# Channel attention: the scores taken from the Gram matrix of x instead of from q and k

**Profile.** One profiled execution on the slowest core, in us unless ns is written; L12 is line 12 of the kernel. 1 busy time (PEld: TensorE's weight loads), 2 busy tenths in 40 slices (PEclk: granted clock), 3 DMA queues, 4 the chain that ended last, 5 costly groups with the idle time before them and its releaser, 6 DMA issues.

```text
span 1891.0 us, 32035 instructions
## 1 busy us (share of the span) xinstructions
PE 1786.9 (94%) x11024; PEld 1248.7 (66%) x11024; DVE 1441.9 (76%) x4621; ACT 1095.3 (58%) x2526; POOL 268.5 (14%) x417
## 2 busy tenths in 40 slices
PE   7999999559999999999999999999999999879998
PEld 3444444237777778777778787777878877644554
DVE  1153524277888888888888888888878988888997
ACT  1131313236667666676666766666656666667776
POOL 0000000011111111111121211111112121101121
PEclk9999999779999999999999999999999999989999
DMA  6000000111101110110100111011010102210000
GB/s 223 22 1 23 1 0 0 44 37 67 47 25 42 40 35 13 58 35 25 58 23 25 46 36 36 12 59 34 14 46 2 47 24 69 78 57 12 24 26 31
DMA packets 40447, 70.77 MB, mean 37 GB/s; under 512 B 2912, under 2 KB 21856, under 8 KB 39264
## 3 DMA queue, kind: packets, MB, share of 16 engines
q1 hardware_dynamic: 40288, 68.73, 11.1%
HBM read 63.47 MB, written 4.19 MB: 36 GB/s over the span
## 4 chain that ended last, share of the span: by engine, by line
PE 71%; DVE 15%; issue 8%; ACT 3%; POOL 3%; DMA 1%; POOLq 0%; SPq 0%; DVEq 0%; ACTq 0%
PE bank L366 17%; PE bank L422 15%; PE bank L476 10%; PE bank L532 8%; PE bank L571 5%; PE bank L496 4%; PE bank L607 3%; PE bank L482 3%; PE bank L455 3%; PE bank L449 1%; DVE nq L1077 1%; DVE nmx L1183 1%; ACT yb L822 1%; PE bank L540 1%; POOL rsC L1362 1%
## 5 line engine op out<-in xcount | busy, mean ns | idle before, releaser
L834 ACT ACTIVATE pr<-bank,nmx 128x512 f32<-128x512 f32 x256 | 174.8, 691 | 141.9 <-DVE nmx L1183 141.5
L422 PE MATMUL bank<-wqs,XQ 128*128 128x256 f16 x2048 | 248.3, 275 | 4.4 <-DVE x L1107 4.4
L476 PE MATMUL bank<-prT,KV 128*128 128x256 f32 x1024 | 244.6, 382 | 0.1
L532 PE MATMUL bank<-kT,qT 128*128 128x512 f32 x512 | 242.9, 597 | 0.7 <-ACT kT L767 0.7
L422 PEld LDWEIGHTS bank<-wqs,XQ 128*128 128x128 bf16 x2048 | 198.9, 99 | 44.9 <-issue 15.5
L476 PEld LDWEIGHTS bank<-prT,KV 128*128 128x128 f32 x1024 | 191.2, 192 | 52.1 <-issue 22.8
L1328 POOL TENSOR_TENSOR rdev<-gvar,cst 128x7 f32<-128x7 f32 x128 | 193.0, 1508 | 10.0
L822 ACT ACTIVATE yb<-bank,rsT 128x128 bf16<-128x128 f32 x512 | 146.2, 373 | 62.8 <-PE bank L482 62.8
L1326 POOL TENSOR_TENSOR gvar<-mvB,geps 128x7 f32<-128x7 f32 x128 | 28.8, 225 | 1041.6 <-DVE mvB L1067 1034.6
L1183 DVE TENSOR_REDUCE nmx<-bank 128x1 f32<-128x512 f32 x256 | 166.6, 680 | 10.5 <-PE bank L532 7.3
L571 PE MATMUL bank<-identf,pr 128*128 128x128 f32 x1024 | 152.1, 277 | 15.2 <-DVE pr L1087 14.8
(11 more groups left out here) (162 smaller groups left out, 3207.9 us busy)
## 6 DMA issues: line engine op xcount, KB each, us to landing
wst<-in_wcat SPq DMA_DIRECT2D x24, 512.0 KB, 3.9
wpst<-in_wproj SPq DMA_DIRECT2D x8, 1024.0 KB, 5.2
wa<-in_wgu SPq DMA_DIRECT2D x16, 512.0 KB, 3.6
xT<-in_xT SPq DMA_DIRECT2D x4, 1024.0 KB, 5.3
x<-in_x SPq DMA_DIRECT2D x4, 1024.0 KB, 12.2
wkx<-in_wkvx SPq DMA_DIRECT2D x8, 512.0 KB, 4.8
wa<-in_wdn SPq DMA_DIRECT2D x8, 512.0 KB, 3.6
wst<-in_wgu SPq DMA_DIRECT2D x4, 1024.0 KB, 5.1
```

What stands on the lines that cost most here:

```text
L422: ins = mm(dst, XQ[:, b, c, k, j * P:(j + 1) * P], w, start=(k == 0 and m == 0), stop=(k == KT - 1 and m == 1))
L476: mm(OB[:, 0:2 * P], KV[:, n % 2, t, P:2 * P], prT[:, st % 2, t, :, :].rearrange("p h s -> p (h s)"), start=(t == 0), stop=(t == ST - 1))
L532: mm(SB_[h][:], qT[:, h, st * P:(st + 1) * P], kT[:, :], start=True, stop=True).then_inc(s["scores_made"], 1)
L834: act_f(pr[:, h, :], SB_[h][:], ACT.Exp, bias=nmx[:, st, h:h + 1], accum_out=su[:, st, h:h + 1]).then_inc(s["exp_done"], 1)
```

**Old kernel.**

| | before |
|---|---|
| time, median of 3 runs (lowest to highest) | 1898.07 us (1894.26 to 1898.26) |
| profiled execution, its own time | 1892.83 us |
| span of the profile | 1891.0 us |
| TensorE matmuls busy, share of the span | 1786.9 us, 94% |
| VectorE busy | 1441.9 us, 76% |
| ScalarE busy | 1095.3 us, 58% |
| GpSimd busy | 268.5 us, 14% |
| last y matmul of stage A ends at about | 353.6 us |

**Reference program.**

```python
def _L0_attn_ref(x, Wq, Wk, Wv, Wo):          # x: (4, 512, 512) f32, the W: (512, 512) f32
    q = jnp.einsum('bse,ef->bsf', x, Wq)
    k = jnp.einsum('bse,ef->bsf', x, Wk)
    v = jnp.einsum('bse,ef->bsf', x, Wv)
    qT, kT, vT = (jnp.swapaxes(m, 1, 2) for m in (q, k, v))
    attn_scores = jnp.einsum('bes,bfs->bef', qT, kT) / np.sqrt(16)      # q^T k, 512 x 512
    attn_weights = jax.nn.softmax(attn_scores, axis=-1)
    attn_output = jnp.swapaxes(jnp.einsum('bef,bfs->bes', attn_weights, vT), 1, 2)
    return jnp.einsum('bse,ef->bsf', attn_output, Wo)

x = _layernorm(x + _L0_attn_ref(x, Wq, Wk, Wv, Wo))
x = _layernorm(x + _L0_xattn_ref(x, ctx_2048, ...))    # begins with _ln(x), then an fp8 rounding
x = _layernorm(x + _L0_ffn_ref(x, w_gate_up, w_down))
```

**Change tried.** The scores are q^T k = Wq^T (x^T x) Wk. The new stage A computes the upper block triangle of G = x^T x (ten of sixteen blocks of 128 x 128, in rows of 512, 384, 256 and 128 columns), fills the six lower blocks with transposes of the upper ones, then computes T = G Wk and the scores Wq^T T. The products wait for single quarters of their operands where they waited for all. Two quarters of v are computed before T and two after the scores; the order of the banks, of ScalarE's copies and of the loads at the start follows this. x of batch 0 is loaded first, in four pieces with a semaphore each. VectorE's four quant_x calls of the batch before, which stood two ahead of the maxima and two behind the scaling of p, now all stand behind it. Its wait for all of x, and ScalarE's wait for the small inputs ahead of its first copy, are gone from the head of their programs.

```diff
+            for t in range(ST):
+                sp.dma_start(x1[:, t], a["x"][0][t * P:(t + 1) * P, :]).then_inc(x0_loaded[t], 16)
+            sp.dma_start(Wv[:], ktile(a["Wv"])).then_inc(s["w_loadedv"], 16)
             load_xT(0, 0)
+            sp.dma_start(Wk[:], ktile(a["Wk"])).then_inc(s["w_loadedk"], 16)
             sp.dma_start(Wq[:], ktile(a["Wq"])).then_inc(s["w_loadedq"], 16)
-            sp.dma_start(Wk[:], ktile(a["Wk"])).then_inc(s["w_loadedk"], 16)
-            sp.dma_start(Wv[:], ktile(a["Wv"])).then_inc(s["w_loadedv"], 16)
...
+            def turn_g(b, j):
+                for i in range(j):
+                    ins = nc.tensor.transpose(bank[j][:, i * P:(i + 1) * P], gm[:, i, j * P:(j + 1) * P], identf[:])
+                ins.then_inc(s["gA_made"], 1)
...
+                if not first:
+                    pe.wait_ge(s["x_loaded"], 16 * (NB - 1))
+                for i in range(KT):
+                    if not first:
+                        pe.wait_ge(s["yA_added"], ST * b + (i + 1 - ST))
+                    for t in range(ST):
+                        if first and i == 0:
+                            pe.wait_ge(x0_loaded[t], 16)
+                        ins = mm(bank[i][:, i * P:D], x1[:, ST * b + t, i * P:(i + 1) * P], x1[:, ST * b + t, i * P:D],
+                                 start=(t == 0), stop=(t == ST - 1))
...
+                value(0, bank[4])
+                pe.wait_ge(s["gA_out"], KT * b + 3)
+                turn_g(b, 3)
+                value(1, bank[5])
...
+                for i in range(KT):
+                    for k in range(KT):
+                        if i == 0:
+                            pe.wait_ge(s["gA_out"], KT * b + k + 1)
+                        ins = mm(bank[i][:], gm[:, k, i * P:(i + 1) * P], Wk[:, k, :], start=(k == 0), stop=(k == KT - 1))
+                    ins.then_inc(s["tA_made"], 1)
+                if not first:
+                    pe.wait_ge(s["vA_out"], KT * b + 2)
+                    turn_xn(b - 1)
...
-                for i in range(ST):
-                    pe.wait_ge(s["qA_out"], ST * b + i + 1)
-                    product(bank[i][:], lambda k: xT[:, slot, k, i * P:(i + 1) * P], lambda k: Wk[:, k, :]).then_inc(s["kA_made"], 1)
-                pe.wait_ge(s["kA_out"], ST * b + ST)
                 for e in range(KT):
-                    if not first:
-                        pe.wait_ge(s["xA_out"], 4 * (KT * b + (e + 1 - KT)))
-                    product(bank[4 + e][:], lambda t: qm[:, t, e * P:(e + 1) * P], lambda t: kA[:, t, :]).then_inc(s["sA_made"], 1)
...
+                    for i in range(KT):
+                        if e == 0:
+                            pe.wait_ge(s["tA_out"], KT * b + i + 1)
+                        ins = mm(bank[e][:], Wq[:, i, e * P:(e + 1) * P], tA[:, i, :], start=(i == 0), stop=(i == KT - 1))
+                    ins.then_inc(s["sA_made"], 1)
...
                 for i in range(ST):
-                    product(bank[i][:], lambda f: vT[:, f, i * P:(i + 1) * P], lambda f: qm[:, f, :]).then_inc(s["yA_made"], 1)
+                    for f in range(KT):
+                        if i == 0:
+                            pe.wait_ge(s["mA_out"], KT * b + f + 1)
+                        ins = mm(bank[i][:], vT[:, f, i * P:(i + 1) * P], gm[:, f, :], start=(f == 0), stop=(f == KT - 1))
+                    ins.then_inc(s["yA_made"], 1)
...
@@ vector
-            dve.wait_ge(s["x_loaded"], 16 * NB)
             for b in range(NB):
-                if b:
-                    quant_x(b - 1, 0)
-                    quant_x(b - 1, 1)
...
                 if b:
-                    quant_x(b - 1, 2)
-                    quant_x(b - 1, 3)
+                    for k in range(KT):
+                        quant_x(b - 1, k)
```

More of the change, by code:

```diff
@@ L129, in build @@
         xT = sb(stA, "xT", [P, 2, KT, S])
-        qm = sb(stA, "qm", [P, ST, D])
-        kA = sb(stA, "kA", [P, ST, D])
+        gm = sb(stA, "gm", [P, KT, D])
+        tA = sb(stA, "tA", [P, KT, D])
         vT = sb(stA, "vT", [P, KT, S])
@@ L202, in build @@
             rowsc_ready dve_own pool_own
-            qA_made kA_made sA_made vA_made mA_made yA_made xA_turned
-            qA_out kA_out pA_exp vA_out mA_out xA_out
+            gA_made tA_made sA_made vA_made mA_made yA_made xA_turned
+            gA_out tA_out pA_exp vA_out mA_out xA_out
             maxA_ready pA_scaled yA_added varA_ready rstdA_ready xn_ready xq_ready
@@ L218, in build @@
         xt_loaded = [sem(f"xt_loaded{i}") for i in range(2)]
+        x0_loaded = [sem(f"x0_loaded{i}") for i in range(ST)]
         block = ctx.enter_context(nc.Block())
@@ L259, in _ @@
             sp.dma_start(Wo[:], ktile(a["Wo"])).then_inc(s["w_loadedo"], 16)
-            for b in range(NB):
+            for b in range(1, NB):
                 sp.dma_start(x1[:, b * ST:(b + 1) * ST], a["x"][b].rearrange("(t p) n -> p t n", p=P)).then_inc(s["x_loaded"], 16)
@@ L376, in turn_xn, with value @@
                     ins.then_inc(s["xA_turned"], 1)
+            def turn_g(b, j):
+                for i in range(j):
+                    ins = nc.tensor.transpose(bank[j][:, i * P:(i + 1) * P], gm[:, i, j * P:(j + 1) * P], identf[:])
+                ins.then_inc(s["gA_made"], 1)
             def stage_a(b, slot, first):
-                pe.wait_ge(xt_loaded[slot], 16 * (b // 2) + 16)
+                def value(f, dst):
+                    product(dst[:], lambda k: Wv[:, k, f * P:(f + 1) * P], lambda k: xT[:, slot, k, :]).then_inc(s["vA_made"], 1)
+                if not first:
[9 more added lines that the diff above has]
+                    if i == 0:
+                        ins.then_inc(s["gA_made"], 1)
+                    else:
+                        if i < 3:
+                            pe.wait_ge(s["gA_out"], KT * b + i)
+                            turn_g(b, i)
+                if first:
+                    pe.wait_ge(s["w_loadedv"], 16)
+                pe.wait_ge(xt_loaded[slot], 16 * (b // 2) + 16)
+                value(0, bank[4])
+                pe.wait_ge(s["gA_out"], KT * b + 3)
+                turn_g(b, 3)
+                value(1, bank[5])
+                if first:
+                    pe.wait_ge(s["w_loadedk"], 16)
+                for i in range(KT):
[7 more added lines that the diff above has]
+                    turn_xn(b - 1)
@@ L390, in stage_a @@
-                for i in range(ST):
-                    pe.wait_ge(s["qA_out"], ST * b + i + 1)
-                    product(bank[i][:], lambda k: xT[:, slot, k, i * P:(i + 1) * P], lambda k: Wk[:, k, :]).then_inc(s["kA_made"], 1)
-                pe.wait_ge(s["kA_out"], ST * b + ST)
-                for e in range(KT):
-                    if not first:
-                        pe.wait_ge(s["xA_out"], 4 * (KT * b + (e + 1 - KT)))
-                    product(bank[4 + e][:], lambda t: qm[:, t, e * P:(e + 1) * P], lambda t: kA[:, t, :]).then_inc(s["sA_made"], 1)
@@ L398, in stage_a @@
[L398 to L401, removed]
+                for e in range(KT):
+                    for i in range(KT):
[3 more added lines that the diff above has]
+                    ins.then_inc(s["sA_made"], 1)
@@ L402, in stage_a @@
+                for f in (2, 3):
+                    if first:
+                        pe.wait_ge(s["vA_out"], f - 1)
+                    else:
+                        pe.wait_ge(s["xA_out"], 4 * (KT * b + (f - 1 - KT)))
+                    value(f, bank[2 + f])
                 if first:
                     pe.wait_ge(s["w_loadedo"], 16)
-                pe.wait_ge(s["pA_scaled"], KT * b + KT)
                 for f in range(KT):
-                    product(bank[4 + f][:], lambda e: pA[:, e, f * P:(f + 1) * P], lambda e: Wo[:, e, :]).then_inc(s["mA_made"], 1)
@@ L407, in stage_a @@
-                pe.wait_ge(s["vA_out"], KT * b + KT)
-                pe.wait_ge(s["mA_out"], KT * b + KT)
-                for i in range(ST):
-                    product(bank[i][:], lambda f: vT[:, f, i * P:(i + 1) * P], lambda f: qm[:, f, :]).then_inc(s["yA_made"], 1)
+                    if f >= 2:
+                        pe.wait_ge(s["vA_out"], KT * b + f + 1)
+                    elif not first:
+                        pe.wait_ge(s["xA_out"], 4 * (KT * b + (f + 3 - KT)))
+                    for e in range(KT):
+                        if f == 0:
+                            pe.wait_ge(s["pA_scaled"], KT * b + e + 1)
+                        ins = mm(bank[4 + (f + 2) % 4][:], pA[:, e, f * P:(f + 1) * P], Wo[:, e, :], start=(e == 0), stop=(e == KT - 1))
@@ L412, in _ @@
+                    ins.then_inc(s["mA_made"], 1)
+                for i in range(ST):
+                    for f in range(KT):
+                        if i == 0:
+                            pe.wait_ge(s["mA_out"], KT * b + f + 1)
+                        ins = mm(bank[i][:], vT[:, f, i * P:(i + 1) * P], gm[:, f, :], start=(f == 0), stop=(f == KT - 1))
```

(39 more changed lines are left out.)

**Estimate beforehand.** Stage A was taken to be bound by TensorE. Gains of 15 + 6 + 4.5 = 25.5 us, nearly all on the path, led to a forecast of 1871.5 us, with a range of 1865 to 1880 us.

**Effect.** The edit saved 1.7% of the run time.

| | before | after |
|---|---|---|
| median time | 1898.11 us (4 runs, 1894.26 to 1898.26) | 1864.08 us (4 runs, 1863.62 to 1864.40) |
| ratio, 95% interval | | 0.9825 [0.9808, 0.9842] |
| profiled execution, its own time | 1892.83 us | 1863.95 us |
| span of the profile | 1891.0 us | 1861.9 us |
| matmuls busy | 1786.9 us | 1761.9 us |

The kernel is faster by 34.0 us by these medians, and by 28.9 us between the two profiled executions. The last two lines of the table place it: in the two traces stage A ends 29.5 us earlier, and what follows it takes 0.5 us longer than before. The 5 us between 28.9 and 34.0 us are not in the two traces; the experiments come back to them.

A forecast was written before the change was run, and what follows sets the result against it.

The forecast's parts named there:

- the Gram matrix: Stage A, TensorE: ten of sixteen blocks plus six transposes take 10.1 us for a product's 13.8, gaining 15 us in all.
- the waits: Stage A, TensorE: whole-operand waits of 3.1 and 2.7 us vanish because work now covers each copy, gaining 6 us.
- The earlier start: Kernel start: TensorE needs only x, loaded first in quarters, and starts near 4.3 us instead of idling 8.8, gaining 4.5 us.
- VectorE's four roundings to fp8: Stage A, between the last scaling of p and first y: four quant_x, 18.3 us, stay hidden behind about 21 us of TensorE.
- The way by which the change could have cost 55 us: Rival: quant_x delays the residual addition and next Gram banks, 18.3 us in three batches, about 1927 us; slower given 0.03.
- ScalarE's copies ahead of the exponentials: Stage A, ScalarE: x_out now precedes the exponentials but runs beside the scores; no cost was counted.

**Why the prediction missed.**

The forecast was 1871.5 us with a range from 1865 to 1880 us; the kernel took 1864.08 us. The direction and the mechanism were right, and the time fell just below the range. The terms of the forecast added up to a gain of 25.5 us; measured were 34.0 us. The steps that failed are the sizes of two terms in stage A, the Gram matrix and the waits, and the time from which the gain was subtracted.

**The main cause of the gain is that one of six products of stage A, which is bound by TensorE, became ten sixteenths of a product and six transposes.** With all sixteen blocks computed and no transposes, and nothing else changed, the kernel took 1883.9 us instead of 1864.08 us, and each batch's period was 4.44 us longer (84.15 against 79.71 us), 17.8 us over four batches. (Stage A ended 16.5 us later in that trace, since it began 0.14 us earlier and the slow first matmuls happened to cost 1.1 us less.) That is the larger half of the 29.5 us by which stage A got shorter.

**The Gram matrix was forecast at 10.1 us and costs 9.29 us.** This is the first term that was mis-sized. The forecast added 0.7 us for weight loads that would hold up the narrowest row, and rounded the transposes up to 0.8 us. The narrow matmuls ran 111 ns apart with weight loads recorded at 190 ns, so the first of these was nothing, and the transposes took 0.66 us. The forecast also took a product at 13.8 us, where it costs 13.73 us. The gain is 17.8 us where 15 were forecast.

**The two waits of TensorE for whole operands were forecast at 6 us and cost 7.9 us.** This is the second one. The forecast took the idle times from the list of waits, 3.1 and 2.7 us. The period itself had 1.97 us per batch that were neither the six products nor the transposes of xn (86.12 less 6 x 13.73 and 1.75 us). The list leaves out the drain of the last matmul ahead of a wait and the wider spacing of the first ones behind it. With the two waits turned into quarter waits in the kernel before, and nothing else, the steady period fell by exactly that, to 84.15 us. The median time fell by 5.8 us only; the traces put the difference at the start and behind stage A, where executions of one kernel differ by as much.

**The earlier start was forecast at 4.5 us and was worth 3.5 us between the two traces.** TensorE starts 5.19 us earlier (3.59 against 8.78 us), more than forecast. But its first 16 instructions took 9.33 us where the same ones take 6.18 us in a later batch, an excess of 3.15 us. The first product of the kernel before, 15.40 against 13.90 us, had an excess of 1.50 us. The forecast had no term for the slow spacing at the beginning. This excess differs between executions: with the full Gram matrix it was 2.03 us at nearly the same start, and in other traces that start near 8.6 us it was 2.21 and 2.67 us. Over all these pairs the start is worth 3.5 to 5.8 us, so the forecast's 4.5 us cannot be called wrong.

**VectorE's four roundings to fp8, moved into one block behind the scaling of p, were forecast to stay hidden, and did.** They ended 2.46 us ahead of the first y, and TensorE waited for no residual addition. The way by which the change could have cost 55 us did not come about. ScalarE's copies ahead of the exponentials cost nothing either.

These terms make 17.76 + 7.88 + 3.54 = 29.18 us, and the traces show 29.54 us. The remaining 0.36 us the forecast did not have: in batch 1 of the kernel before, the transposes of xn began some 0.3 us late behind VectorE and took longer than the later ones, and in the changed kernel they stand behind the product G Wk and do not wait.

**The rest of the miss is the base.** The forecast subtracted from 1898.07 us, the median of three runs, two of which were at the long end of a scatter. Its terms would give 1872.6 us from there; it states 1871.5 us, and the 1.1 us between have no source. The profile from whose rows the terms came ran in 1892.83 us. In the later runs the kernel before had medians of 1894.99 us (16 runs) and 1896.99 us (13 runs), between 1893.25 and 1899.78 us. The changed kernel's four runs lie within 0.8 us. So the change is worth 31 to 33 us against these wider bases, of which stage A explains 29.5 us.

The long executions of the kernel before are those with a lower granted clock. In 39 timed runs of it, all 16 that took 1896.99 to 1899.78 us had a mean granted clock of 0.978 or 0.979, and all 17 that took 1893.25 to 1894.74 us had 0.980 or 0.981. The place is most likely the handover between the stages. There TensorE waits 13.9 and then 8 us, its granted clock falls to half, and when it comes back differs. With 41 spare matmuls at the handover the kernel before ran between 1892.97 and 1894.42 us in ten runs. The kernel with the full Gram matrix lost about 4 us there against the changed one, with the clock back later. Open ends remain. No long execution of the kernel before was caught in a trace. The same filling widened the scatter of the changed kernel from 0.8 to 3.1 us, in four runs each. And why the changed kernel lost nothing at the handover in its trace, while the one with the full Gram matrix did, is not shown.

**What to carry to other kernels.**

Where a stage is bound by TensorE, take the size of a wait from the period, as the period less its products, and not from the list of idle times; here that was 1.97 against 1.45 us per batch. In this kernel a symmetric product was worth cutting to its triangle even where that left rows of 128 columns in f32: a transpose cost TensorE 0.11 us, and the copies that it made necessary held nobody up. Subtract a sum of terms from the time of the execution whose trace gave the terms, and widen the range by the scatter of the timed runs: three runs may be drawn from one end of it.

**What was unexpected of the hardware.**

- An f32 weight load of 128 x 128 is recorded at 190 ns, yet pairs of load and matmul with 128 columns followed each other every 111 ns.
- The first matmuls of a program run at double spacing for a time that differs by execution. Against the same instructions undisturbed, the excess was 3.15 us with a first matmul at 3.59 us, 2.03 us with one at 3.45 us, 1.69 us at 6.87 us, and 1.50, 2.21 and 2.67 us at 8.78, 8.60 and 8.58 us. Two of these, 1.50 and 2.21 us, are from the same program.
- Without start and excess, the end of stage A repeats to 0.01 us (343.30 us in two traces of the kernel before, 317.30 us in two of kernels with the change).
- Behind the idle handover the granted clock is a mixture of its levels for 80 us (0.66, 0.51, 0.84 and 0.71 in windows of 20 us), and the time from the end of stage A to the end of the kernel ranged from 1537.4 to 1542.0 us over six traces of kernels with the same instructions there, the longest with the clock back latest. The Trainium skill, "TensorE: Matmul & The Clock Gate", section "What's actually happening", says that the clock is halved when TensorE has been idle, that it knows only these two levels, and that the moment of change varies from run to run. The windows agree on the fall behind idle time, and the traces on a moment that varies.
- Filling the idle time with 41 matmuls gained the kernel before 3.1 us by medians (ratio 0.9986 [0.9976, 0.9995]). For the changed kernel the 1.0 us between the medians lies within the scatter.
